# First selective scan: adding one and three casts moved to ScalarE, logarithm and gates at other steps

**Profiler page.** One profiled execution on the slowest core, in us unless ns is written; L12 is line 12 of the kernel. 1 busy time (PEld: TensorE's weight loads), 2 busy tenths in 40 slices (PEclk: granted clock), 3 DMA queues, 4 the chain that ended last, 5 costly groups with the idle time before them and its releaser, 6 DMA issues. The chain is left out here.

```text
span 1174.1 us, 16462 instructions
## 1 busy us (share of the span) xinstructions
PE 892.4 (76%) x4956; PEld 650.9 (55%) x4956; DVE 867.6 (74%) x1504; ACT 609.9 (52%) x1217; POOL 536.2 (46%) x416
## 2 busy tenths in 40 slices
PE   6556756999896999999999966577777734775744
PEld 2122225887784898988989851344444423464523
DVE  5898987788866678788788768887787336465665
ACT  5535525323334777777777735435544222453435
POOL 0676632454544564554645212257778610453022
PEclk8788996999998899999999966789999857887858
DMA  4000006011101100000000030034555420000001
GB/s 108 1 1 0 1 15 239 27 45 36 36 18 45 28 17 26 27 13 27 15 26 13 2 121 1 24 84 114 116 125 125 102 49 10 1 1 2 3 1 36
DMA packets 39538, 49.24 MB, mean 42 GB/s; under 512 B 7664, under 2 KB 32128, under 8 KB 38752
## 3 DMA queue, kind: packets, MB, share of 16 engines
q1 hardware_dynamic: 33344, 39.71, 11.3%
q0 software_dynamic: 6144, 8.92, 4.5%
HBM read 40.87 MB, written 7.75 MB: 41 GB/s over the span
## 5 line engine op out<-in xcount | busy, mean ns | idle before, releaser
L590 POOL TENSOR_TENSOR ssm_dbu<-ssm_du,ssm_b_sb 128x1024 f32<-128x1024 f32 x31 | 73.9, 2384 | 59.8 <-ACT ssm_b_sb L533 36.0
L2078 POOL TENSOR_TENSOR attn_k<-attn_kg,attn_rk 128x512 fp32r<-128x512 f32 x32 | 41.3, 1289 | 127.9 <-ACT attn_rk L1988 111.9
L1605 DVE TENSOR_TENSOR_SCAN mix_state<-bank,mix_dbu 128x1024 f32<-128x1024 f32 x32 | 73.2, 2288 | 25.0 <-POOL mix_dbu L1508 21.8
L280 PE MATMUL bank<-moe_xt,moe_w1s 128*128 128x512 f32 x288 | 76.3, 416 | 7.8 <-ACT moe_act L867 7.8
L655 DVE TENSOR_TENSOR_SCAN ssm_state<-bank,ssm_dbu 128x1024 f32<-128x1024 f32 x32 | 73.0, 2282 | 8.1 <-ACT bank L523 5.5
L894 ACT CAST moe_hid<-moe_scaled 128x512 fp32r<-128x512 f32 x48 | 28.4, 620 | 97.2 <-DVE moe_scaled L1010 97.2
L1508 POOL TENSOR_TENSOR mix_dbu<-XN,mix_b_sb 128x1024 f32<-128x1024 f32 x24 | 68.2, 2844 | 18.1 <-ACT mix_b_sb L1414 13.3
L2008 ACT ACTIVATE attn_probs<-bank,attn_shift,attn_rq 128x256 f32<-128x256 f32 x128 | 71.5, 566 | 5.1 <-DVE attn_shift L2127 4.2
L1520 POOL DMA_INDIRECT sum_rows<-mix_y,mix_row x32 | 51.1, 1598 | 49.4 <-ACT mix_y L1429 35.2
L280 PEld LDWEIGHTS bank<-moe_w2s,moe_hid 128*128 128x128 f32 x576 | 72.2, 191 | 1.9
L280 PE MATMUL bank<-moe_w2s,moe_hid 128*128 128x256 f32 x576 | 72.8, 283 | 0.0
(11 more groups left out here) (397 smaller groups left out, 2507.7 us busy)
## 6 DMA issues: line engine op xcount, KB each, us to landing
mix_gu<-in_gu SPq DMA_DIRECT2D x32, 256.0 KB, 3.3
moe_w<-in_w SPq DMA_DIRECT2D x24, 256.0 KB, 2.6
attn_wqkv<-in_wqkv SPq DMA_DIRECT2D x16, 256.0 KB, 2.7
mix_down<-in_down SPq DMA_DIRECT2D x32, 128.0 KB, 2.1
moe_wraw<-in_up SPq DMA_DIRECT2D x2, 1024.0 KB, 12.5
moe_wraw<-in_down SPq DMA_DIRECT2D x2, 1024.0 KB, 14.4
attn_wo<-in_wo SPq DMA_DIRECT2D x16, 128.0 KB, 2.5
X<-in_x SPq DMA_DIRECT2D x2, 512.0 KB, 5.9
```

What stands on the lines that cost most here:

```text
L280: ins = nc.tensor.matmul(out, x(i), y(j), start=not into and first and n == 0, stop=into or (last and n == len(terms) - 1), skip_group_che ...
L590: nc.gpsimd.tensor_tensor(dbu[:, r, :, :], du[:, :, columns(h)], b_sb[:, r, :].unsqueeze(1).to_broadcast([P, 2, HALF]), ALU.mult).then_inc ...
L1605: nc.vector.tensor_tensor_scan(flat(state[:, n % 2, :, :]), flat(c.bank[:, DECAY:DECAY + 2, :]), flat(dbu[:, n % 2, :, :]), 0.0, ALU.mult, ...
```

**Starting point.**

- median of 3 runs: 1174.62 us (1174.28 to 1176.98)
- profiled execution: 1176.06 us, span 1174.1 us
- mean granted TensorE clock: 0.876
- busy over the span: TensorE, VectorE, ScalarE, GpSimd: 892.4, 867.6, 609.9, 536.2 us
- VectorE: a scan and a weighing, start to start, undisturbed: 3.31 us
- VectorE: the subtraction for the remainder, second half (line 289): 0.93 us
- VectorE: delta of the second half (line 646): 1.22 us
- ScalarE: logarithm (line 504), gates (line 537), second half: 1.06, 1.91 us
- GpSimd: a product and a tile of the norm, steps 3 to 5: 2.35 and 1.22 us

**Reference program.**

```python
delta = softplus(dt_proj_w @ dt_lo + dt_proj_b)
A = -exp(A_log)
def step(state, xs):
    d_t, B_t, C_t, u_t = xs
    dA = exp(d_t[..., None] * A)
    state = state * dA + (d_t * u_t)[..., None] * B_t[:, None, :]
    y_t = einsum('ben,bn->be', state, C_t)
    return (state, y_t)
y = (y + D * u) * silu(z)          # z is the layer norm of x
```

**Modification.** For both halves, one plus the exponential is computed on ScalarE right behind the exponential (an Identity with a bias of one), and VectorE keeps the two operations of the correction. For the second half, the three casts of the split of B and C go to ScalarE, behind the decays of steps 3 and 5; the two subtractions stay on VectorE, behind steps 5 and 7, and the correction of the second half moves from step 6 to step 8. The logarithm of the second half stands behind the decays of step 10 instead of 12, and the gates, which stood behind it, behind those of step 13, each with its own pair of table loads.

```diff
--- before.py
+++ after.py
@@ -341,6 +342,7 @@
         exp_ready, one_ready, ln_ready = s.sem("exp_ready"), s.sem("one_ready"), s.sem("ln_ready")
         delta_ready, du_ready = s.sem("delta_ready"), s.sem("du_ready")
         sz_ready, abs_ready = s.sem("sz_ready"), s.sem("abs_ready")
+        cast_ready, rest_ready = s.sem("cast_ready"), s.sem("rest_ready")
         b_in_psum, c_in_psum, b_copied = s.sem("b_in_psum"), s.sem("c_in_psum"), s.sem("b_copied")
         first_dbu, dbu_ready = s.sem("first_dbu"), s.sem("dbu_ready")
         decay_ready, scanned = s.sem("decay_ready"), s.sem("scanned")
@@ -496,15 +498,14 @@
             def exponentials(h):
                 a.wait_ge(abs_ready, 2 * h + 2)
                 nc.scalar.activation(t_exp[:, :, columns(h)], t_one[:, :, columns(h)], ACT.Exp, scale=-1.0).then_inc(exp_ready, 1)
-
-            def logarithm(h, between=None):
+                a.wait_ge(exp_ready, h + 1)
+                nc.scalar.activation(t_one[:, :, columns(h)], t_exp[:, :, columns(h)], ACT.Identity, bias=c.ones[:, 0:1]).then_inc(one_ready, 1)
+
+            def logarithm(h):
 
                 nc.scalar.preload_act_table_set("natural_log")
                 a.wait_ge(one_ready, h + 1)
                 nc.scalar.activation(t_ln[:, :, columns(h)], t_one[:, :, columns(h)], ACT.Ln).then_inc(ln_ready, 1)
-                if between:
-                    nc.scalar.preload_act_table_set("silu_and_others")
-                    between()
                 nc.scalar.preload_act_table_set("exp_and_others")
 
             def zero_first(r):
@@ -531,6 +532,15 @@
                     a.wait_ge(first_dbu, 1)
                     wait(a, dbu_ready, n - 2)
                 nc.scalar.copy(b_sb[:, n % 2, :], c.bank[:, B0, :]).then_inc(b_copied, 1)
+
+            def cast_parts():
+                a.wait_ge(raw_ready, 1)
+                nc.scalar.copy(bc[:, columns(1)], raw[:, :]).then_inc(cast_ready, 1)
+
+            def cast_rests():
+                a.wait_ge(rest_ready, 1)
+                nc.scalar.copy(bc[32:64, columns(1)], rest[32:64, :])
+                nc.scalar.copy(mid[64:96, :], rest[64:96, :]).then_inc(cast_ready, 1)
 
             def gates():
                 a.wait_ge(ln.xn_ready, NT)
@@ -571,8 +581,17 @@
                 if n + 1 < STEPS:
                     copy_b(n + 1)
                 decays(n)
-                if n == STATES - 4:
-                    logarithm(1, gates if load else None)
+                if n == 3:
+                    cast_parts()
+                if n == 5:
+                    a.wait_ge(bc_ready, 1)
+                    cast_rests()
+                if n == 10:
+                    logarithm(1)
+                if n == 13 and load:
+                    nc.scalar.preload_act_table_set("silu_and_others")
+                    gates()
+                    nc.scalar.preload_act_table_set("exp_and_others")
 
         @block.gpsimd
         def _(pool):
@@ -629,15 +648,23 @@
             def take_bc(h, src):
                 split_parts(nc, chain, bc[:, columns(h)], src, rest[:, :], mid[:, :]).then_inc(bc_ready, 1)
 
-            def add_one(h):
+            def correct(h):
 
                 cs = columns(h)
-                v.wait_ge(exp_ready, h + 1)
-                nc.vector.tensor_scalar(t_one[:, :, cs], t_exp[:, :, cs], 1.0, None, ALU.add).then_inc(one_ready, 1)
                 v.wait_ge(one_ready, h + 1)
+                v.wait_ge(relu_ready, 2 * h + 2)
                 chain.done(nc.vector.scalar_tensor_tensor(t_exp[:, :, cs], t_one[:, :, cs], 1.0, t_exp[:, :, cs],
                                                           ALU.subtract, ALU.subtract))
                 chain.done(nc.vector.tensor_tensor(relu[:, :, cs], relu[:, :, cs], t_exp[:, :, cs], ALU.subtract))
+
+            def take_rest():
+
+                v.wait_ge(cast_ready, 1)
+                nc.vector.tensor_tensor(rest[:, :], raw[:, :], bc[:, columns(1)], ALU.subtract).then_inc(rest_ready, 1)
+
+            def take_last_part():
+                v.wait_ge(cast_ready, 2)
+                nc.vector.tensor_tensor(bc[64:96, columns(1)], rest[64:96, :], mid[64:96, :], ALU.subtract).then_inc(bc_ready, 1)
 
             def finish_delta(h):
 
@@ -688,7 +715,7 @@
             for et in range(2):
                 nc.vector.tensor_scalar(diagD[:, et, :], c.ident[:, :], cols[:, 2, et:et + 1], None,
                                         ALU.mult).then_inc(diag_ready, 1)
-            add_one(0)
+            correct(0)
             finish_delta(0)
             v.wait_ge(delta_ready, 1)
             nc.vector.tensor_tensor(du[:, :, columns(0)], delta[:, :, columns(0)], U[:, :, columns(0)], ALU.mult).then_inc(du_ready, 1)
@@ -705,11 +732,12 @@
                 if n == FIRST_LN - 1 and load:
                     v.wait_ge(x_in, NH * 16)
                     ln.vector_statistics(nc, v, chain, c)
-                if n == 4:
-                    v.wait_ge(raw_ready, 1)
-                    take_bc(1, raw[:, :])
-                if n == 6:
-                    add_one(1)
+                if n == 5:
+                    take_rest()
+                if n == 7:
+                    take_last_part()
+                if n == 8:
+                    correct(1)
                 if n == STATES - 3:
                     finish_delta(1)
             weigh(STEPS - 1)
```

**Predicted.** VectorE was taken to bound the changed stretch. 5.53 + 3.16 - 2.8 - 0.1 = 5.8 us less gave 1168.8 us, 8 times in 10 between 1165.3 and 1172.0 us; faster by over 0.3% with 0.82.

**Outcome.** The kernel needs nearly the same time, 0.38% less.

| | before | after |
|---|---|---|
| median of runs taken side by side | 1177.25 us (22 runs) | 1172.24 us (22 runs) |
| ratio of the times | | 0.9962, 95% interval 0.9949 to 0.9976 |
| span of the profiled execution | 1174.1 us | 1168.5 us |
| mean granted TensorE clock | 0.876 | 0.884 |
| busy: VectorE, ScalarE | 867.6, 609.9 us | 864.9, 615.1 us |

The ratio is 0.38% less, or 4.5 us of 1174.6 us (2.8 to 6.0 us). One execution of the changed kernel took 4652 us and is left out of the ratio as disturbed. The predicted 5.8 us lies inside the interval of the difference. The median of 1172.24 us does not lie inside the predicted 1165.3 to 1172.0 us, partly because the kernel before took 1177.25 us beside it instead of the 1174.62 us of its first three runs.

A forecast was written before the change was run, and what follows sets the result against it.

The forecast's parts named there:

- 5.53 us leave VectorE: Second half, VectorE: three casts (0.41, 0.42, 2.45 us) and the addition of one (2.25 us) leave, counted as gain.
- The wait for the remainder: Before the scan of step 6: ScalarE makes casts, copy and decays only after the remainder, leaving VectorE idle about 2.8 us.
- The subtractions that stay are not of that kind: VectorE, second half: the long cast and addition overlap a GpSimd product; the remaining subtractions do not; no size given.
- The logarithm's piece is 3.2 us shorter and closes the wait: ScalarE, between two decays: about 3.6 us instead of 6.8 us, removing the 3.16 us wait of the scan at 96.30 us.
- The gates' piece is covered by the sum for delta: ScalarE's second piece, about 4.5 us, is 2.3 us shorter; VectorE's 1.22 us sum covers the remaining 0.8 us.
- 0.1 us in front of the first scan: Adding one on ScalarE delays the logarithm 1 us; with VectorE's 0.4 us idle and one operation less, 0.1 us lost.
- simply moved along: Stages behind the scan stage should start earlier with it and otherwise stay unchanged.
- The lower clock: Later TensorE-heavy stages: mean clock 0.866 instead of 0.876 would cost 10 us, ending at 1179 us; slower given 0.04.

**Why the prediction was right in its direction and wrong in its terms.**

**The main cause.** The kernel became faster (ratio 0.9962, 0.9949 to 0.9976) because ScalarE's one absence of 6.8 us, for table loads, logarithm and gates, became two, and both now lie beside work that VectorE has to do between two scans. The logarithm lies beside the correction of the second half, which moved from step 6 to step 8, and the gates beside the sum for delta. The 3.16 us wait in front of the scan of step 13 is gone. With only the block taken apart and the correction moved to step 8, all casts and the addition left on VectorE, the ratio was 0.9959 (0.9939 to 0.9979) and the stage took 124.2 us from the scan of step 2 to the next stage, as with the full change (124.1 us; 127.0 us before). Taking the block apart without moving the correction gave 1.9 of these 2.9 us in the trace and a ratio of 1.0002 (0.9978 to 1.0026). The work moved to ScalarE and the correction at step 8, with the block in one piece, gave a ratio of 1.0016 (0.9999 to 1.0033). With the correction moved, the decays in front of the logarithm start 6.94 us earlier against the scan: 5.46 us are the correction itself, more than the 1.58 us of wait that taking the block apart had left, and 1.48 us are a row of B that TensorE had ready earlier. That the first is enough alone is reckoned, not tested, and the correction at step 8 by itself was not run.

**5.53 us leave VectorE: removed, but not gained.** The prediction counted the busy time of the three casts and the addition of one as gain, less a wait of 2.8 us. They did leave VectorE. Yet the stretch from the scan of step 2 to that of step 9 takes 35.20 us instead of 34.75 us. Two things took it back.

- *The wait for the remainder was undersized.* The prediction counted 2.8 us of idle VectorE in front of the scan of step 6, since ScalarE makes two casts, a copy and the decays behind the remainder. It was 3.46 us (its own terms, 0.5 + 0.5 + 0.58 + 1.30, add up to 2.88 us): the casts took 0.62 and 0.61 us one behind the other instead of 0.5 us each, and about 0.1 us went by at each handing over. With the two casts one step later the wait was gone and the stage was 3.8 us shorter in the trace than with the full change (ratio to the kernel before 0.9951, 0.9926 to 0.9977).
- *"The subtractions that stay are not of that kind" failed.* The prediction saw that the long cast and the long addition overlapped a GpSimd product, and took the subtractions to be free of that. At their new places they met products too: the last subtraction of the split took 2.15 us instead of 0.93 us and the correction 2.58 + 1.47 us instead of 1.46 + 1.22 us. With the remainder's subtraction 0.21 us shorter, that is 1.22 + 1.37 - 0.21 = 2.4 us more. With the last subtraction put directly in front of the correction, the three took 5.05 us instead of 6.20 us. What the prediction took for the length of the moved work was in large part the meeting itself: with GpSimd idle, in the first half, the long cast takes 0.42 us and not 2.45, the addition 0.69 us and not 2.25. So 3.6 of the 5.53 us were stretching, and two thirds of that came back with the operations that stayed.

So it is 5.53 us less, 3.46 + 2.4 us more, and 0.2 us because step 5 now starts with the end of GpSimd's product: 0.5 us more in all, and 0.45 us were measured.

**The logarithm's piece is 3.2 us shorter and closes the wait: right in its effect, wrong in its reason.** The wait went (16.48 to 13.25 us from the scan of step 9 to that of step 13, 3.2 us less). But the prediction set the shorter piece behind step 10 and reckoned with the slack of step 12, that is, with how far ScalarE's decays in front of the piece run ahead of the scan there. With only the block taken apart, the piece left a wait of 1.58 us in front of the scan of step 11. The decays in front of it start 1.32 us behind the scan of step 9 there, since ScalarE's copy of B waited 3.85 us for TensorE; behind step 12 they started 0.33 us in front of the scan of step 11. The trace of the kernel before showed it already: its decays of step 10 start 1.19 us behind the scan of step 9 (81.01 and 79.82 us). With the correction at step 8, which the prediction did not mention in this place, the decays of step 10 lead the scan of step 9 by 5.11 us (74.69 and 79.80 us).

**The gates' piece is covered by the sum for delta: right.** Behind the gates the scan of step 14 started without a wait in the full change, and with only the block taken apart as well.

**0.1 us in front of the first scan: not shown.** It started at 34.08 us instead of 33.96 us, which fits. But in a kernel with the same code up to there it started at 32.73 us, so two profiles cannot show 0.1 us.

**The sum.** The prediction had 5.8 us from two terms, 2.7 us net from the work moved and 3.2 us from the wait at step 13. The second was there, and the first was a loss of 0.45 us. From the scan of step 2 on the trace shows 2.9 us, 0.25%, at the lower end of the measured 0.24% to 0.51%. That 5.8 us still lies inside this interval is luck. In the two profiles the later stages gave another 2.2 us, but that part scatters by 6.3 us over the seven profiles, so whether they simply moved along stays open. The lower clock, which the prediction named as the way to a slower kernel, did not come: the mean was 0.884 against 0.876 in the profiles, and 0.868 to 0.886 over 21 runs. The starts of step 2 alone scatter by 3.9 us between profiles, so a prediction of the absolute time to 3.4 us on either side was also too narrow.

**What to carry to other kernels.**

An absence of an engine that feeds a pipeline is best put where its consumer has other work between two rounds anyway: here the place of VectorE's correction (4 to 5.4 us) decided whether a 3.6 us logarithm on ScalarE cost 0 or 1.6 us. When a block moves to another step, read the slack of that step and do not carry over the slack of the old one: it was 1.65 us less here. Before moving operations to an idle engine, read what that engine's program order makes wait behind them: a cast that depended on the consumer, put in front of the consumer's next input, cost 3.46 us, and one step later 0.2 us were left. And do not count the busy time that leaves an engine as gain while it is long only by a meeting with another engine: the operations that stay can stretch into it.

**What the runs showed of the hardware.**

VectorE operations with two inputs in SBUF are stretched by a GpSimd product that is under way, as casts and additions are (2.45 us instead of 0.42, 2.25 us instead of 0.69). GpSimd's timeline of the full change:

```profile
69.43 2.36 POOL L609 TENSOR_TENSOR ssm_dbu<-ssm_du,ssm_b_sb 128x1024 f32<-128x1024 f32 x1
...
74.83 2.35 POOL L609 TENSOR_TENSOR ssm_dbu<-ssm_du,ssm_b_sb 128x1024 f32<-128x1024 f32 x1 [1.40 <-DVE ssm_state L682]
77.17 2.19 POOL L224 TENSOR_SCALAR XN<-X,ssm_ln_mv,ssm_ln_rstd 128x256 f32<-128x256 f32 x1
```

VectorE's last subtraction of the split of B and C, from 70.19 us, ended at 72.34 us, 0.55 us behind the end of the product (71.79 us). Its correction from 75.68 us ended at 78.26 us, 1.08 us behind the end of the next (77.18 us), and takes 1.23 us with GpSimd idle, in the first half. It goes the other way too: in the kernel with ScalarE's two casts one step later, a correction that ran from 71.84 to 73.06 us stretched GpSimd's product from 72.10 us to 3.17 us, and the correction's second operation then ended 1.08 us behind that product:

```profile
72.10 3.17 POOL L609 TENSOR_TENSOR ssm_dbu<-ssm_du,ssm_b_sb 128x1024 f32<-128x1024 f32 x1
```

The weighings, which read one operand from PSUM, kept their 1.19 to 1.21 us beside every product. The Trainium skill, on its page "SBUF — State Buffer", section "SBUF: two separate sides", says that VectorE and GpSimd take turns on a shared pair of ports, that whoever starts first holds it for the whole instruction, and that a VectorE operation with two SBUF inputs is among those concerned. Beside the products the trace agrees, by the ends above. Beside the norm's tiles, which read one tensor, it does not agree in full: the correction's second operation took 1.47 us instead of 1.22 us while the tile from 77.17 to 79.36 us was under way, and ended only 0.41 us behind it (79.77 us), so it did not stand until the tile was over. There the measurement decides.
